# Moving the PSUM copies of later V projections from VectorE to ScalarE

**Profile.** How to read it: one execution, slowest core, us unless ns; L and a number is a source line. 1 busy time by engine, 2 the same in 40 slices (tenths; PEclk the granted TensorE clock), 3 DMA queues, 4 the chain that set the end, 5 groups by cost and what they waited for, 6 DMA issues and landing times.

```text
span 1223.9 us, 16262 instructions; the slowest of 8 cores (1214.2 to 1223.9 us)
## 1 busy us (share of the span) xinstructions
PE 1111.9 (91%) x5825; PEld 493.0 (40%) x5900; DVE 680.7 (56%) x798; ACT 515.9 (42%) x597; POOL 95.4 (8%) x134
## 2 busy tenths in 40 slices
PE   0369879999999999999899989999999999999997
PEld 0145323434434344354343433444334444444443
DVE  4545786476565755756655444853465333333388
ACT  1016556787878877887687886000000000000000
POOL 0200120000000000000001112101101010000000
PEclk9999899999999999999999999999999999999999
DMA  8996663224152241431226465553501230201023
GB/s 258 192 195 164 196 183 63 77 60 121 36 122 62 70 104 35 86 81 35 53 61 106 77 104 106 95 173 51 87 2 23 46 55 15 69 1 69 1 120 155
DMA packets 78993, 110.49 MB, mean 90 GB/s; under 512 B 47905, under 2 KB 47905, under 8 KB 78914
## 3 DMA queue, kind: packets, MB, share of 16 engines
q1 hardware_dynamic: 55602, 67.40, 20.3%
q0 software_dynamic: 20192, 42.03, 18.6%
q10 hardware_dynamic: 3120, 0.01, 0.1%
HBM read 110.29 MB, written 16.91 MB: 104 GB/s over the span
## 4 chain that ended last, share of the span: by engine, by line
PE 74%; DVE 11%; DMA 6%; DVEq 5%; issue 3%; ACT 0%; SPq 0%; ACTq 0%; POOLq 0%
PE P L627 30%; PE P L580 17%; PE P L496 8%; PE P L568 8%; PE P L528 4%; PE P L507 4%; DMA mod<-wmod 3%; DVEq L794 2%; DVE facc L978 2%; DVE xr L795 1%; DVE raw L768 1%; DVEq L785 1%; DVE st L783 1%; DMA rbc<-recips 1%; PE P L473 1%
## 5 line engine op out<-in xcount | busy, mean ns | idle before, releaser
L444 ACT ACTIVATE PT<-P 128x1024 bf16<-128x1024 f32 x512 | 497.8, 1022 | 148.0 <-PE P L570 135.6
L580 PE MATMUL P<-PT,Vt 128*65 128x512 bf16 x1024 | 271.0, 387 | 19.7 <-DVE raw L768 19.2
L978 DVE SCALAR_TENSOR_TENSOR facc<-P,wgate,facc 128x1024 bf16<-128x1024 f32 x112 | 143.8, 1284 | 201.1 <-PE P L627 195.2
L580 PEld LDWEIGHTS P<-PT,Vt 128*65 128x65 bf16 x1024 | 93.5, 111 | 184.9 <-issue 131.8
L627 PE MATMUL P<-wv_sb,h2T 128*128 128x512 bf16 x500 | 114.3, 383 | 0.7 <-issue 0.2
L627 PE MATMUL P<-wk_sb,h2T 128*128 128x512 bf16 x503 | 110.7, 379 | 0.5
L627 PE MATMUL P<-wo_sb,h2T 128*128 128x512 bf16 x502 | 110.3, 379 | 0.5
L627 PE MATMUL P<-wq_sb,h2T 128*128 128x512 bf16 x453 | 100.5, 379 | 0.6
L568 PE MATMUL P<-Qn,Kt 64*128 64x512 bf16 x256 | 79.6, 382 | 7.0 <-ACT PT L444 5.3
L568 PE MATMUL P<-Qx,Kt 64*128 64x512 bf16 x256 | 80.7, 386 | 0.9 <-ACT PT L444 0.9
L570 PE MATMUL P<-Qn,Kt 64*128 64x512 bf16 x256 | 80.7, 386 | 0.0
(11 more groups left out here) (125 smaller groups left out, 919.3 us busy)
## 6 DMA issues: line engine op xcount, KB each, us to landing
mod<-wmod POOLq DMA_DIRECT2D x32, 512.0 KB, 5.0
xin<-x SPq DMA_DIRECT2D x16, 512.0 KB, 6.6
mod<-wmod SPq DMA_DIRECT2D x16, 512.0 KB, 11.6
xr<-x SPq DMA_DIRECT2D x16, 512.0 KB, 5.2
rbc<-recips SPq DMA_DIRECT2D x32, 256.0 KB, 4.5
xnew<-xr SPq DMA_DIRECT2D x16, 512.0 KB, 5.1
wq_sb<-ew POOLq DMA_DIRECT2D x16, 256.0 KB, 6.1
wk_sb<-ew POOLq DMA_DIRECT2D x16, 256.0 KB, 7.7
```

Source lines behind the costliest of these rows:

```text
L444: q.activation(PT[n % 4][:, :], S[n % 3][:, :], AF.Exp, bias=-3.0, scale=0.125).then_inc(sem["exp_done"])
L580: mm = q.matmul(PV[0:65, :], v4[:, h % 4, 2 * p + i, :], cols(PT[n % 4], i, 512), start=(p == 0 and i == 0), stop=(p == 7 and i == 1))
L978: q.scalar_tensor_tensor(acc, ps[:, :], w, acc, ALU.mult, ALU.add).then_inc(sem["job_free"])
```

**Timings so far.**

- time, median of 3 runs: 1225.68 us (1225.49 to 1226.66)
- the profiled execution's own time: 1225.43 us
- its span, slowest core: 1223.9 us (cores 1214.2 to 1223.9)
- TensorE matmul busy: 1111.9 us (91%)
- VectorE busy: 680.7 us (56%)
- ScalarE busy: 515.9 us (42%), in the first 28 of 40 slices
- granted TensorE clock, mean of a core: 0.990 to 0.994
- V casts from PSUM, 128x512 (line 747): 32, median 694 ns

**Computes.**

```python
mod = (_silu(L0_c) @ L0_wmod).reshape(L0_c.shape[0], 6, 1, -1)
sa, ca, ga, sb, cb, gb = (mod[:, k] for k in range(6))
ga, gb = (sign(v) * jnp.maximum(jnp.abs(v), 0.25) for v in (ga, gb))   # sign(0) = 1
h = _layernorm(x) * (1 + ca) + sa
# attention, E = 1024, S = 2048, 16 heads of 64
Q, K, V = ((h @ w + b).reshape(B * 16, S, 64) for w, b in ((wq, bq), (wk, bk), (wv, bv)))
attn = softmax(jnp.einsum('bqd,bkd->bqk', Q, K) / 8)
out = jnp.einsum('bqk,bkd->bqd', attn, V).reshape(B, S, E) @ wo + bo + h
x = x + ga * (layernorm(out) * gamma + beta)
# experts
h = _layernorm(x) * (1 + cb) + sb
gate = softmax(h @ gate_w + gate_b); w = gate * (gate >= 0.1); w = w / sum(w)
x = x + gb * sum(w[:, e:e + 1] * (h @ expert_w[e] + expert_b[e]) for e in range(8))
```

**Modification.** The V units of groups 2 to 7 (24 of 32) are no longer taken out of PSUM by a VectorE `tensor_copy` but by a ScalarE `activation` with the function Copy, to the same place and in the same type. ScalarE does it in its own order, right behind the second exponential that follows the last pair of the unit: with `ENDS` the unit's last block, behind step `2 * ENDS + 4`. VectorE neither copies these units nor waits for them.

```diff
+VALUES = [u for u in ORDER if u[0] == "V" and u[1] >= 2]
...
+    def take_values(q, u):
+
+        kind, g, j = u
+        q.wait_ge(sem["unit_done"], UNIT[u] + 1)
+        q.activation(v4[:, 2 * (g % 2) + j // 2, 8 * (j % 2):8 * (j % 2 + 1), 0:64],
+                     MISC.rearrange("p (g d) -> p g d", g=8), AF.Copy).then_inc(sem["unit_free"])
...
             q.activation(PT[n % 4][:, :], S[n % 3][:, :], AF.Exp, bias=-3.0, scale=0.125
                          ).then_inc(sem["exp_done"])
+            for u in VALUES:
+                if n == 2 * ENDS[UNIT[u]] + 4:
+                    take_values(q, u)
...
         ps = MISC
-        q.wait_ge(sem["unit_done"], k + 1)
+        if kind != "V" or g < 2:
+            q.wait_ge(sem["unit_done"], k + 1)
...
-        if kind == "V":
+        if kind == "V" and g < 2:
             i, hh = j // 2, j % 2
             q.tensor_copy(v4[:, 2 * (g % 2) + i, 8 * hh:8 * (hh + 1), 0:64],
                           ps.rearrange("p (g d) -> p g d", g=8)).then_inc(sem["unit_free"])
```

**Effect.** The kernel needs nearly the same time, 0.29% less.

The change made the kernel faster by 0.29%: the ratio to the kernel before is 0.9971 (95% interval 0.9959 to 0.9983), the median 1221.88 us against 1225.7 us.

The account below looks back on a forecast made before the run. The prediction took TensorE to set the time in the attention stretch. Gains of 1.9 and 2.0 us, with nothing charged for ScalarE, summed to 3.9 us; it forecast 1222.0 us, between 1219.3 and 1225.8.

Parts of the forecast that it names:

- The chunk copy: In four or five odd heads with V units and a layer norm behind, TensorE's 0.41 us loss goes: about 1.9 us.
- The GBb unit: In head 11, VectorE can begin this unit 2.0 us earlier, which comes off TensorE's single wait of 3.0 us.
- ScalarE, forecast nothing: 24 copies of 0.5 to 0.6 us at the end of pairs displace ScalarE's 0.45 us wait; nothing charged.
- The route to a slower kernel: ScalarE's order holds TensorE, 24 times up to 0.57 or 13.7 us against 3.9 us gained: 1235.5 us; chance of slower 0.08.

**Why the forecast came out right.**

The forecast was 1222.0 us, from two terms of 1.9 and 2.0 us and nothing charged for ScalarE. The measured median was 1221.88 us, the ratio 0.9971. That the two times agree to 0.1 us is luck: the first term was 0.3 us too small, the second 0.8 us too large, 0.3 us was lost that no term covers, and the sum of what was found in the traces, 3.2 us, lies 0.7 us under the forecast sum.

**The main cause** is that VectorE, which works in a fixed order, no longer stands at seven V units just ahead of work that TensorE waits for. With ScalarE taking only those seven of the 24 units the kernel was as fast as with all of them (ratio 0.9958, interval 0.9936 to 0.9980; heads 2 to 12 took 440.56 us, with all 24 441.25, before 444.44).

**The chunk copy, forecast 1.9 us: right place and reason, 2.2 us measured.** In heads 3, 5, 7, 9 and 11 the copy of a context chunk at step 16 came 0.41 us too late, because the cast four steps before it had waited for TensorE and pushed a layer norm and a product in front of the copy. With only the five casts at that place moved, heads 3, 5, 7 and 9 became 0.44 us shorter each, as in the change, and head 11 about 0.45 us on the cores where GpSimd struck nothing (42.11 to 41.66): 2.2 us in all. With 18 casts that stand elsewhere moved, nothing was gained (heads 2 to 12 took 444.35 us against 444.44).

**The GBb unit, forecast 2.0 us: right place, wrong reason and size.** GBb is the modulation vector `gb` spread over the partitions; TensorE makes it in head 11 and waits until VectorE has taken it out. The step said that moving the last V cast of head 11 lets VectorE begin with it 2.0 us earlier, namely by the cast, its wait and the gap (1.19 + 0.69 + 0.1), and that TensorE's wait of 3.0 us falls by as much. Moved alone, that cast gained 0.1 to 0.3 us on six of the eight cores. The time freed was the time of a GpSimd addition (2.13 us), and VectorE's next instruction, a layer norm that reads two SBUF tensors, then took 3.06 instead of 1.28 us beside it. With GpSimd's addition put off and the same single cast moved, the instruction took 1.28 us and head 11 fell from 42.1 to 40.91 us. VectorE was then 0.77 us early, and TensorE still waited 0.35 us while VectorE took the unit out; so of the wait of 1.56 us on that core no more than 1.2 us could be gained, even with VectorE early. In the change the collision is still there (2.97 to 3.25 us on all cores), but two earlier casts of head 11 are gone as well, so the layer norm starts earlier and VectorE is on time all the same; the five casts ahead of the chunk copies alone left head 11 at 41.66 us, and with the last two casts of the head added it took 40.47 us, so this term is 1.2 us. The forecast had read the wait from the profiled slowest core, where its 3.0 us was itself made longer by the same collision (the layer norm took 2.69 us before the change); six of the eight cores waited 1.6 to 1.8 us.

**ScalarE, forecast nothing: right.** A copy takes 0.60 us, holds the next exponential by 0.50 us, and fits into ScalarE's idle time of two pairs; no wait of TensorE for it shows in the trace. But it fills half of it: about 0.5 us are left for each unit (4.77 us for two pairs, less the 4.26 us that ScalarE works in them), 0.2 us for the first unit of a head, where ScalarE has a reciprocal root to do as well; and with every unit copied twice, the second copy at 0.67 us, ScalarE set the pace (4.93 us for two pairs) and TensorE waited about 0.34 us for a copy once in each of heads 3, 5, 7, 9 and 11. That cost 1.05 us in each of heads 3, 5, 7 and 9 and left no gain (ratio 1.0008, interval 0.9992 to 1.0025). The route to a slower kernel that the forecast named was therefore close, one more copy for each unit away.

**What the sum left out.** Short gaps of VectorE, in which it waits for nothing that the profile shows, moved to other heads: head 6 lost one (-0.36 us), heads 10 and 12 got one (+0.33 and +0.36), 0.33 us net against the change. Heads 3, 5, 7 and 9 gave -1.77 us and head 11 -1.74 us, so heads 2 to 12 changed by -1.77 - 1.74 + 0.33 = -3.2 us (444.44 to 441.25, median of the cores). On cores 4 and 5, where the collision had lengthened head 11 already before, they fell by 5.4 and 5.3 us (from 446.66 and 446.54). The ratio, which is of the slowest core, gives 3.6 us, with an interval of 2.1 to 5.0, so it does not contradict either; the first heads and the last ones vary by more than a microsecond between cores and cannot settle the rest.

Two slips without weight here: 1225.7 less the sum of 3.9 us is 1221.8, not 1222.0; and in the section on the profile before, ScalarE is busy in the first 25 slices, not 28, and the attention ends later than 700 us (the last chunk copy of core 0 is at 753.6 us).

**What to carry over.**

Work taken off an engine that is not the bottleneck pays only where that engine is late for something the bottleneck waits for; look for those waits, see what stands ahead of each in the late engine's order, and count only these. Time freed in a fixed order is filled by what comes next, at another moment: look at what else runs in that slot, GpSimd's work above all, before the freed time is booked. A copy moved to another engine has to fit into that engine's idle time over the whole period in which it recurs, and the idle time left behind it is the margin; the longest wait that still shows (here 0.28 us) can be less than that margin (here about 0.5 us), and the tightest period sets it (here 0.2 us).

**What the hardware showed.**

- A VectorE instruction that reads two SBUF tensors and starts while GpSimd works on SBUF tensors ran longer, by nearly what was left of GpSimd's instruction: 3.06 instead of 1.28 us when it started 0.15 us behind GpSimd's addition of 2.13 us, 2.62 instead of 0.69 us when it started 0.06 us behind one of 2.12 us, and 1.53 instead of 1.28 us when it started 1.68 us behind one of 2.12 us (core 6 before the change). Each ended as if it had waited for GpSimd to finish, to within 0.2 us. The other way round, GpSimd's addition took 3.03 instead of 2.13 us where VectorE had begun 0.24 us before it. A VectorE cast out of PSUM in the same place took its usual 0.69 us. The Trainium skill says the same, "SBUF — State Buffer", section "Who interferes with whom": VectorE with two SBUF inputs and a GpSimd operation that reads SBUF exclude each other, and the one that starts second waits. The numbers here agree, to within 0.2 us.
- VectorE has gaps of 0.24 to 0.45 us in which it waits for nothing that the profile shows. With fewer instructions in its program they stand elsewhere, at the same instruction on all cores that were looked at: ahead of the reciprocal that precedes the copy at the end of head 6 before the change, ahead of the first chunk copy of head 11 after it. At such places each made its head 0.33 to 0.36 us longer. What they are was not tried. The first two lines are core 0 before the change, the next one core 0 after it.

```profile
408.28 0.20 DVE L773 RECIPROCAL rc<-sumc 128x8 f32<-128x8 f32 x1 [0.24 <-issue]
408.40 0.67 DVE L768 COPY raw<-P 65x512 f32<-65x512 f32 x1
```

```profile
567.17 0.69 DVE L783 COPY raw<-P 65x512 f32<-65x512 f32 x1 [0.25 <-issue]
```
